# The output bias of the attention half is added to x by GpSimd before x is stored, instead of after x is loaded again

**Profile.** How to read it: one execution, slowest core, us unless ns; L and a number is a source line. 1 busy time by engine, 2 the same in 40 slices (tenths; PEclk the granted TensorE clock), 3 DMA queues, 4 the chain that set the end, 5 groups by cost and what they waited for, 6 DMA issues and landing times.

```text
span 892.4 us, 15380 instructions
## 1 busy us (share of the span) xinstructions
PE 863.7 (97%) x5030; PEld 755.2 (85%) x5030; DVE 745.1 (83%) x1761; ACT 527.7 (59%) x933; POOL 282.6 (32%) x280
## 2 busy tenths in 40 slices
PE   6999999999989999999999999999999999999997
PEld 4898989898878888978789897887978889787896
DVE  6889989899997588887988879788887878879776
ACT  4667656575556647474565746657474574845634
POOL 1033212111131426334152442525334162342421
PEclk9999999999999999999999999999999999999999
DMA  9143343443411122314222241322314223151201
GB/s 329 38 139 129 124 153 119 142 143 114 156 61 57 63 69 73 119 48 164 71 94 94 71 144 68 117 94 71 118 52 160 75 90 118 47 165 66 76 25 48
DMA packets 45684, 91.46 MB, mean 102 GB/s; under 512 B 4944, under 2 KB 29392, under 8 KB 45648
## 3 DMA queue, kind: packets, MB, share of 16 engines
q1 hardware_dynamic: 45232, 90.20, 29.7%
q10 hardware_dynamic: 416, 0.80, 0.3%
HBM read 52.71 MB, written 38.27 MB: 102 GB/s over the span
## 4 chain that ended last, share of the span: by engine, by line
PE 87%; DVE 6%; issue 3%; ACT 2%; DMA 1%; POOL 0%; DVEq 0%; POOLq 0%; ACTq 0%
PE pH L1222 30%; PE pO L1364 13%; PE pH L1383 13%; PE pO L1403 13%; PE pO L1369 7%; PE pO L1261 3%; PE pO L1222 3%; PE pT L1212 2%; PE pT L1286 2%; PE pH L1286 1%; DVE x2T_l L1049 1%; DMA qkv_raw<-qkv_w_dram 1%; DVE hT_l L1014 1%; ACT pH L652 1%; ACT hT_h L657 1%
## 5 line engine op out<-in xcount | busy, mean ns | idle before, releaser
L298 POOL TENSOR_TENSOR rstd<-veps,half 128x4 f32<-128x4 f32 x62 | 75.1, 1212 | 356.7 <-DVE veps L291 354.9
L1364 PE MATMUL pO<-w_hl,hT_h 128*128 128x512 f32 x512 | 131.2, 393 | 0.0
L1014 DVE TENSOR_TENSOR hT_l<-pH,hT_h 128x512 fp32r<-128x512 f32 x128 | 85.5, 687 | 48.2 <-ACT hT_h L657 48.1
L652 ACT ACTIVATE pH<-pH,b1c 128x512 f32<-128x512 f32 x128 | 84.7, 662 | 53.0 <-PE pH L1222 46.1
L702 ACT ACTIVATE u_sb<-pH,cols 128x512 f32<-128x512 f32 x128 | 87.7, 690 | 38.3 <-PE pH L1383 37.1
L1364 PEld LDWEIGHTS pO<-w_hl,hT_h 128*128 128x128 f32 x512 | 92.1, 189 | 16.6
L1136 DVE TENSOR_TENSOR uT_l<-u_sb,uT_h 128x512 fp32r<-128x512 f32 x128 | 88.7, 693 | 5.8 <-ACT uT_h L706 1.3
L1383 PE MATMUL pH<-x2T_h,fq 128*128 128x512 f32 x256 | 80.9, 399 | 10.8 <-DVE hT_l L1014 10.8
L669 ACT ACTIVATE x1T_h<-x 128x512 fp32r<-128x512 f32 x28 | 16.1, 624 | 108.5 <-DMA x<-x_blocks 108.5
L1383 PE MATMUL pH<-x2T_l,fq 128*128 128x512 f32 x256 | 80.0, 395 | 0.0
L657 ACT ACTIVATE hT_h<-pH 128x512 fp32r<-128x512 f32 x128 | 77.0, 601 | 4.0
(11 more groups left out here) (167 smaller groups left out, 1890.0 us busy)
## 6 DMA issues: line engine op xcount, KB each, us to landing
x_blocks<-blocks SPq DMA_DIRECT2D x28, 512.0 KB, 2.7
src_sb<-src_dram SPq DMA_DIRECT2D x16, 512.0 KB, 4.1
x_dram<-x_sb SPq DMA_DIRECT2D x16, 512.0 KB, 2.9
x_in<-x_dram SPq DMA_DIRECT2D x16, 512.0 KB, 3.7
r_sb<-src_dram SPq DMA_DIRECT2D x16, 512.0 KB, 3.3
out_dram<-o_sb SPq DMA_DIRECT2D x15, 512.0 KB, 3.4
x<-x_blocks SPq DMA_DIRECT2D x56, 128.0 KB, 2.9
x_turned<-x_blocks SPq DMA_DIRECT2D x56, 128.0 KB, 2.9
```

The source lines that it names most:

```text
L298: nc.gpsimd.tensor_tensor(rstd[n][:], veps[n][:], half4[:], ALU.pow).then_inc(scale_done[n], 1)
L652: nc.scalar.activation(pH[:, m % 4], pH[:, m % 4], ACT.Gelu, bias=b1c[:, m:m + 1]).then_inc(g_done, 1)
L1014: nc.vector.tensor_tensor(hT[1][:, m], pH[:, m % 4], hT[0][:, m].bitcast(F32), ALU.subtract).then_inc(hl_done, 1)
L1364: return nc.tensor.matmul(pO[:, t % 2], hT[0][:, m, t * P:(t + 1) * P], w2_hl[:, m], start=m == 0, stop=m == M - 1)
```

**Old kernel.**

| what | value |
|---|---|
| time, median of 3 runs | 891.11 us (890.59 to 893.16) |
| the profiled execution's own time | 894.22 us |
| its span | 892.4 us |
| TensorE matmul busy | 863.7 us (97%) |
| VectorE busy | 745.1 us (83%) |
| ScalarE busy | 527.7 us (59%) |
| GpSimd busy | 282.6 us (32%) |
| add of the bias to x_in, GpSimd, 16 times | 41.7 us, mean 2608 ns |
| share of TensorE in the chain that ended last | 87% |
| TensorE busy in 50:200 us | 150.0 us |
| TensorE busy in 400:800 us | 391.9 us |
| granted TensorE clock | full in all slices |

**Reference program.**

```python
xhat = layer_norm(src, g1, be1)
qkv = xhat @ qkv_w + qkv_b
y = linear_attention(elu(q) + 1, elu(k) + 1, v)          # 16 heads of 16
x = src + (y @ out_w + out_b)                            # out_b is the bias that is moved
h = gelu(layer_norm(x, g2, be2) @ w1 + b1)
x2 = layernorm(src + x + h @ w2 + b2)
out = layernorm(x2 + relu(x2 @ ternary(W1) + fb1) @ ternary(W2) + fb2)
```

**Patch.** The bias is added on GpSimd to `x_sb`, right after the residual of a sequence, once per attention step. The store of x waits for that add, and stands one step later in SyncE's program (after the next load of src and ahead of the turning of the normalised source). In the MLP half the add to `x_in` is gone: the statistics, the normalisation and the sum with the residual wait for the load of x alone. The last three adds are placed between the first GpSimd operations of the MLP half.

```diff
--- before.py
+++ after.py
@@ -327,6 +327,8 @@
                     else:
                         sp.wait_ge(x_done, 2 * (i + 3 - RING))
                     sp.dma_start(src_sb[:, slot], rows_of(src_rows, i + 2)).then_inc(s_src[slot], 16)
+                if i >= 2:
+                    store_x(i - 2)
                 if turns:
                     sp.wait_ge(blocks0_done, i + 2 - DIRECT)
                     sp.dma_start(xhat_blocks, src_blocks).then_inc(s_blocks0, 16)
@@ -334,9 +336,10 @@
                     for j in range(P // Q):
                         sp.dma_start(*turned_quadrant(src_turned, xhat_blocks, j)).then_inc(s_turned0, 16)
 
-                if exists(i, 1):
-                    sp.wait_ge(x_done, 2 * i)
-                    sp.dma_start(rows_of(x_dram, i - 1), x_sb[:]).then_inc(s_stored, 16)
+            def store_x(i):
+
+                sp.wait_ge(xb_done, i + 1)
+                sp.dma_start(rows_of(x_dram, i), x_sb[:]).then_inc(s_stored, 16)
 
             attention_step(0)
             sp.dma_start(f1_raw[:], fw1.rearrange("(c p) n -> p c n", p=P)).then_inc(s_f1, 16)
@@ -347,7 +350,7 @@
             for i in range(1, S - 2):
                 attention_step(i)
 
-            sp.wait_ge(s_stored, 16 * (S - 3))
+            sp.wait_ge(s_stored, 16 * (S - 4))
             sp.wait_ge(w_lo, 2)
             sp.dma_start(x_in[:], rows_of(x_dram, 0)).then_inc(s_x, 16)
             sp.dma_start(r_sb[:], rows_of(src_rows, 0)).then_inc(s_res, 16)
@@ -390,7 +393,8 @@
                     load_residual(i + 2)
 
             load_x(1)
-            attention_step(S)
+            store_x(S - 2)
+            store_x(S - 1)
             load_residual(1)
             sp.wait_ge(s_stored, 16 * S)
             mlp_step(0, True)
@@ -414,11 +418,11 @@
             pool.memset(eps4[:], LN_EPS).then_inc(setup_act, 1)
             pool.wait_ge(setup_act, 6)
 
-            def add_bias(j):
-
-
-                pool.wait_ge(s_x, 16 * (j + 1))
-                nc.gpsimd.tensor_tensor(x_in[:], x_in[:],
+            def add_bias(i):
+
+
+                pool.wait_ge(x_done, 2 * (i + 1))
+                nc.gpsimd.tensor_tensor(x_sb[:], x_sb[:],
                                         row_out[:].rearrange("p (o d) -> p o d", o=1).broadcast_to([P, T, D]),
                                         ALU.add).then_inc(xb_done, 1)
 
@@ -448,6 +452,10 @@
                 if i >= DIRECT - 1:
                     src_moments(i + 2)
                 scale(pool, LN_SRC, i + 2)
+                if i >= 1:
+                    if i == 1:
+                        pool.wait_ge(s_rows_out, 16)
+                    add_bias(i - 1)
 
             scale(pool, LN_SRC, 0)
             scale(pool, LN_SRC, 1)
@@ -457,16 +465,15 @@
                     low_part(w_scaled[:], [w[:].rearrange("p a b -> p (a b)") for w in w1s], 0)
                 if i == 3:
                     low_part(w2_raw[:], [w2_hl[:, :, 0:D], w2_hl[:, :, D:2 * D]], 1)
-            pool.wait_ge(s_rows_out, 16)
-            add_bias(0)
             scale(pool, LN_X, 0)
+            add_bias(S - 3)
 
 
             def mlp_step(i, back, front, ahead):
                 if front:
 
                     pool.wait_ge(s_res, 16 * (i + 2))
-                    pool.wait_ge(xb_done, i + 2)
+                    pool.wait_ge(s_x, 16 * (i + 2))
                     nc.gpsimd.tensor_tensor(r_sb[:], r_sb[:], x_in[:], ALU.add).then_inc(r_done, 1)
                     pool.wait_ge(r_done, 2 * (i + 1) + 1)
                     pool.wait_ge(x1_done, T * (i + 2))
@@ -477,9 +484,12 @@
                     scale(pool, LN_Z, i - 1)
                 if back and front:
                     add_ffn_bias(i)
+                elif not back:
+                    add_bias(S - 2)
                 if ahead:
-                    add_bias(i + 2)
                     scale(pool, LN_X, i + 2)
+                if not back:
+                    add_bias(S - 1)
                 if ahead:
                     scale(pool, LN_R, i + 1)
 
@@ -638,7 +648,7 @@
             for i in range(LAST, S - 1):
                 attention_step(i)
 
-            act.wait_ge(xb_done, 1)
+            act.wait_ge(s_x, 16)
             normalise(LN_X, 0, x_in, x1)
             kv_part(S - 1)
             split(S - 2, yTp, yh_done, yT)
@@ -674,7 +684,7 @@
                     act.wait_ge(x1Tp, 2 * j)
                 else:
                     act.wait_ge(x1l_done, 2 * j)
-                act.wait_ge(xb_done, j + 1)
+                act.wait_ge(s_x, 16 * (j + 1))
                 normalise(LN_X, j, x_in, x1)
 
             def mlp_step(i, front, ahead):
@@ -870,7 +880,7 @@
                     stats(LN_SRC, j, src_sb[:, slot], (2,))
                 elif ahead:
                     if n == LN_X:
-                        dve.wait_ge(xb_done, 1)
+                        dve.wait_ge(s_x, 16)
                         stats(LN_X, 0, x_in)
                     else:
                         src_stats(j, slot)
@@ -1015,7 +1025,7 @@
                                         ALU.subtract).then_inc(hl_done, 1)
 
             def x_stats(j):
-                dve.wait_ge(xb_done, j + 1)
+                dve.wait_ge(s_x, 16 * (j + 1))
                 stats(LN_X, j, x_in)
                 aggregate(LN_X, j)
```

**Predicted.** TensorE, busy 97% of the span, was taken to bound the kernel. Sum: 891.1 - 10.2 (waits on hT_l) - 1 (junction) + 0.5 (queueing) = 880.4 us, range 876.5 to 886.5.

**Outcome.** The changed kernel takes 883.15 us (median of 4 executions, 882.91 to 883.16) beside 892.13 us (890.59 to 893.16, 4 executions) for the kernel before. The ratio is 0.99, 95% interval 0.9882 to 0.9919. Timed again in a later comparison it took 882.91 us (882.61 to 883.45) beside 895.99 us (891.03 to 900.37), ratio 0.9862 (0.9808 to 0.9916). The changed kernel repeats within 1 us; the kernel before does not.

What follows compares the result with a forecast made beforehand.

Steps and rivals of the forecast that it cites:

- its collision with the split of x2T_l: MLP steps: x2T_l operations take 3.49 us under the add, 1.29 us otherwise; TensorE waits about 1.35 us, about every second step.
- The alternative: MLP half: theory 2 on record, that the statistics of x start earlier; no size or chance given in the prediction.
- 7 or 8 waits of 1.35 us each: MLP loop: TensorE's waits behind the late split of hT_l, removed by the change; 9.5 to 10.8 us.
- The base of the sum: Whole kernel: the 891.1 us of the kernel before, from which the forecast gains were subtracted.
- a net gain of 1 us: Junction: compare's 1.81 us TensorE wait goes; sequence 13's add pushes r_sb adds back 2.4 us into next compares.
- queueing of transfers: Attention half: TensorE has no idle time in 50:200, nothing to gain; a little queueing may cost 0 to 1 us.
- The strongest way to end slower: Later store of x delays xT; TensorE waits 1.2 us in 12 steps, 14 us, about 894 us; slower 0.06.
- the small terms: In the sum: 1 us gained at the junction and 0.5 us added for queueing in the attention half.

**Why the prediction was right or wrong.**

The main cause of the gain: in the MLP half the GpSimd add of the bias to x_in (2.4 us, data in SBUF) ran into the split of x2T_l on VectorE, and the two exclude each other. A held x2T_l operation took 2.9 instead of 0.69 us, TensorE then waited 1.35 us for hT_l (the operation behind it on VectorE), and the step took 38.67 instead of 37.08 us. The profiled execution before had 8 such steps; after the change there are none, and the stretch from 354 us to the end is 12.8 us shorter. What shows it: with the add left in the MLP half but started only once x2T_l was done, the kernel before took 882.25 us instead of 900.42 us beside it; with a different add of the same size put at the old place, the changed kernel went from 883 back to 898 us; with that add laid on the split in all 13 loop steps, it took 904 us. (The 883 us are from other executions than the 898 and 904; a variant of the changed kernel timed beside these two took 881.56 us.)

The Trainium skill, "SBUF — State Buffer", section "Who interferes with whom", has a rule for this: VectorE shares its second port pair with GpSimd, and a VectorE operation with two SBUF inputs contends there with a GpSimd operation that reads SBUF. By the same section a VectorE operation in a two-port mode, which casts and tensor_scalar can enter, contends with GpSimd too, and the one that issues first has the pair for the whole instruction while the other blocks fully. The traces agree: x2T_l and kf (two SBUF inputs), the cast of x2T_h and the ternary compare were held; hT_l, k and y, which read one operand from PSUM, kept their durations; and the add was the late one when it came second (2.84 us). That the port is where they meet is the page's; the runs show the exclusion, and no GpSimd operation that only writes was tried.

Point by point:

- That the bias add itself is off TensorE's path and that its collision with the split of x2T_l is what costs: right. The alternative, that the statistics gain by waiting for the load alone, gives nothing: they start 4.8 us after the split begins in both kernels, and the kernel that keeps them behind the add took 882.25 us.
- The forecast removed 7 or 8 waits of 1.35 us each, 9.5 to 10.8 us, and used 10.2. There were 8 such waits, 10.8 us in all, so the count and the wait were right; what one is worth was too small. A held step is 1.60 us longer than a free one: of one pair of steps, 38.67 and 37.08 us, TensorE sat idle for 1.35 us in the held one and was busy 0.24 us longer with its matmuls (37.32 and 37.08 us). By step lengths the 8 were worth 12.8 us.
- The base of the sum failed by more. The held steps were counted in the profiled execution, which took 894.22 us, and subtracted from the median of other executions, 891.11 us. That one is 3.1 us shorter and, at 1.6 us each, had about two held steps fewer (an estimate; it has no trace).
- Where the halves meet, a net gain of 1 us was forecast: the first ternary compare goes free, and the bias add of sequence 13 pushes the two adds to r_sb (the residual) onto the next ones. Both happened. The gain was 1.6 us, but the pushed adds took 1.7 us back, so the net is nothing. With the two adds to r_sb moved behind the ternary weights, the kernel took 881.56 us and those 1.7 us were back; that the 1.6 us come from the compare is read from the two traces, where the compare went from 2.30 to 0.44 us and the wait of 1.81 us behind it is gone.
- In the attention half, 0 to 1 us was forecast for queueing of transfers. The size is right (0.9 us) and the mechanism is not, which is luck: the bias add pushes the 4.6 us subtraction for the low part of w2 from 77.49 to 82.75 us, onto kf, whose operation took 2.75 instead of 0.67 us. All eight traces agree: from the first product of kf and v to the one at about 88 us it is 64.3 us in the three without the change in this half and 65.2 us in the five with it. No run undid it, so it stays a reading of traces.
- The strongest way to end slower, that the later store of x crowds the transfers that turn the source, so that TensorE waits in 12 steps: it did not happen. TensorE is busy 100.0 of 100 us in 100 to 200 us, before and after. Each attention step now has its bias add, and den, y and k, which run under it on VectorE, read PSUM and kept their durations.

Put together, from the profiled execution: 894.2 - 12.8 (the held steps) + 0.9 (kf) - 1.6 (the compare) + 1.7 (the adds to r_sb) + 0.6 (a later start of that execution) = 883.0 us; 883.14 us was measured. The forecast of 880.4 us was 2.7 us too low, and it came as near as that because its errors partly cancel. The base made it 3.1 us too low, and the small terms 2.1 us too low (1.1 where the halves meet, 0.4 in the attention half, 0.6 at the start); pricing the held steps at 10.2 instead of 12.8 us made it 2.6 us too high. The direction and the mechanism were right; that the range of 876.5 to 886.5 us held the result owes something to errors that cancelled.

**What to carry to other kernels.**

When one VectorE operation is sometimes three or four times its own usual length, look for a GpSimd operation that ends where it ends, and move either; a single wait on the GpSimd side can be worth as much as moving the work. Before a GpSimd operation is moved, look at the VectorE operations under its new place, and at those under whatever it pushes back: in these traces those with two operands in SBUF, the cast and the compare from SBUF were held, and those with an operand in PSUM were not. If such a collision hangs on when a transfer lands, the kernel's time varies from run to run, and a count of events may only be subtracted from the time of the execution it was counted in.

**What the runs showed of the hardware that was not expected.**

- A margin of less than 0.1 us decides 2.2 us, and the exclusion holds both ways. In the three traces where an add meets x2T_l by chance (39 adds in the loop steps), the 25 that started 0.22 to 0.51 us after the first of the two x2T_l operations held the second, and however early they started they ended 2.94 to 2.96 us after that first operation began. The 14 that started 0.58 to 1.06 us after it found the second operation under way or about to begin, held nothing, and ended 3.55 to 3.57 us after the first began, so they had been made to wait.
- This makes the kernel before vary from 890.6 to 902.1 us over its 32 executions in the three comparisons, where the changed kernel stays within 882.6 to 883.5 us over 8. The granted clock was 0.996 or more in every execution for which it is on record.
- VectorE's reciprocal (0.35 us), its statistics of z (0.75 us for two) and its block transposes (1.31 us for two, 1.29 us elsewhere) kept their durations under the adds to x_sb and r_sb, although all of them work on SBUF; each reads a single operand there.
- Between two adds that follow each other after less than 0.1 us, VectorE got exactly one held operation in: the compare ended at 261.41 us, where the adds change at 261.12 and 261.20; the next one took 2.76 us and ended only at 264.21, after the add that ran until 263.66. The four traces with three adds in a row all show it.
